# Reordering the vector work behind the last scan, the first gate and up products, and the low halves of h

### What is the reference?

```python
def reference(x, ctx_1024, ...):
    x = x + ssm(ctx_1024, layernorm(x), ...)       # selective scan, 16 states, gated by silu(z)
    x = x + ffn(layernorm(x), lut, gate_idx, up_idx, down_idx)
    return x

def ffn(x, lut, gate_idx, up_idx, down_idx):       # x: tokens x 512, INTER = 1376, 16 entries in lut
    gate = einsum('bsh,oh->bso', x, lut[gate_idx])
    up   = einsum('bsh,oh->bso', x, lut[up_idx])
    h = silu(gate) * up
    return einsum('bsh,oh->bso', h, lut[down_idx])
```

### What does the change do?

The lowest bit of the second tree block moves between the two token tiles; the three masks and pair seven of the first block move behind the first normalized tile; bit and pair seven of the third block move behind the splits. Eight table products, whose result is not used, run on TensorE after the accumulations. The first part of block 0 multiplies all high parts before all low parts, and waits for each on its own. The low parts of h of blocks 0 to 9 are computed on VectorE instead of GpSimd, one tree block later.

```diff
+        WARM_TURN = 8
...
 (GpSimd)
             for j in range(TREE):
                 low_down(j)
-                for i in GATES[j]:
-                    low_h(i)
...
 (VectorE, in select(j, i))
-                if i == 0 and j + 2 < TREE:
+                if i == 0 and j:
+                    for k in GATES[j - 1]:
+                        low_h(k)
+                if i == 0 and j and j + 2 < TREE:
                     lowest_bit(j + 2)
                     line_seven(j + 2)
...
-            def last_low_h(j):
+            def low_h(j):
                 r = rows(j)
                 dve.wait_ge(S["hhi_ready"], j + 1)
                 dve.tensor_tensor(h_lo[0:r, j, :], q_gate[0:r, j % RING, :], h_hi[0:r, j, :], ALU.subtract)\
-                    .then_inc(S["last_low"], 1)
+                    .then_inc(S["hlo_ready"], 1)
...
             lowest_bit(0)
-            line_seven(0)
-            lowest_bit(1)
-            for i in range(3):
-                mask(0, i)
...
                 dve.tensor_scalar(nsc[:, 1, tt:tt + 1], mv2[:, tt, 0:1], -1.0, None, ALU.mult)\
                     .then_inc(S["fin_stat"], 1)
+                if tt == 0:
+                    lowest_bit(1)
...
                                   ALU.add, ALU.mult).then_inc(S["xn_ready"], 1)
+                if tt == 0:
+                    for i in range(3):
+                        mask(0, i)
+                    line_seven(0)
             select(0, 0)
...
             line_seven(1)
+            lowest_bit(2)
+            line_seven(2)
             for j in range(TREE):
                 for i in range(1 if j == 0 else 0, 3):
                     select(j, i)
                 for i in GATES[j]:
                     gate(i)
+            for i in GATES[TREE - 1]:
+                low_h(i)
             for i in GATES[TREE]:
                 gate(i)
-                last_low_h(i)
+                low_h(i)
...
 (TensorE)
             pe.wait_ge(S["accd_done"], TT)
+            for _ in range(WARM_TURN):
+                pe.matmul(bank[GU_BANK[0]][:], table[:, 0, :], table[:, 0:4, :].rearrange("p q c -> p (q c)"),
+                          start=True, stop=True)
...
-                    for g in range(KG):
+                    both = ((xt_hi, S["xhi_ready"]), (xt_lo, S["xlo_ready"]))
+                    if j == 0 and part == 0:
+                        order = [(g, i) for i in range(2) for g in range(KG)]
+                    else:
+                        order = [(g, i) for g in range(KG) for i in range(2)]
+                    for k, (g, i) in enumerate(order):
+                        v, ready = both[i]
                         if j == 0 and part == 0:
-                            pe.wait_ge(S["xlo_ready"], g // 2 + 1)
-                        for i, v in enumerate((xt_hi, xt_lo)):
-                            m = pe.matmul(bank[GU_BANK[j % 4]][0:r, part * TO:(part + 1) * TO],
-                                          w_gu[:, c0 + g * r:c0 + (g + 1) * r], v[:, g, :],
-                                          start=(g == 0 and i == 0), stop=(g == KG - 1 and i == 1))
+                            pe.wait_ge(ready, g // 2 + 1)
+                        m = pe.matmul(bank[GU_BANK[j % 4]][0:r, part * TO:(part + 1) * TO],
+                                      w_gu[:, c0 + g * r:c0 + (g + 1) * r], v[:, g, :],
+                                      start=(k == 0), stop=(k == 2 * KG - 1))
```

More of the change, by code:

```diff
@@ L183, in mamba_ffn @@
             bit0_ready masks_ready pairs_act line_seven picked level wdhi_ready wdlo_ready gu_ready tanh_ready q_ready
-            hs_ready hhi_ready hlo_ready last_low dn_ready out_ready out_stored""".split()
+            hs_ready hhi_ready hlo_ready dn_ready out_ready out_stored""".split()
         S = {name: sem(name) for name in names}
@@ L966, in down_waits @@
             def down_waits(j):
[L967 to L970, removed]
+                pe.wait_ge(S["hlo_ready"], j + 1)
                 if j >= JD:
```

### What does the profiler show before the change?

How to read it: one execution, slowest core, us unless ns; L and a number is a source line. 1 busy time by engine, 2 the same in 40 slices (tenths; PEclk the granted TensorE clock), 3 DMA queues, 4 the chain that set the end, 5 groups by cost and what they waited for, 6 DMA issues and landing times.

```text
span 260.4 us, 3284 instructions; the slowest of 8 cores (255.7 to 260.4 us)
## 1 busy us (share of the span) xinstructions
PE 216.1 (83%) x1077; PEld 115.4 (44%) x1077; DVE 235.3 (90%) x438; ACT 188.5 (72%) x301; POOL 119.6 (46%) x68
## 2 busy tenths in 40 slices
PE   7995896289898798879887986898805899999995
PEld 2441243035343343334343444443405688778771
DVE  0698899999999999999999999999999899999912
ACT  1228899646988868986788686999993599887210
POOL 0200640545627753884487358744711056445430
PEclk9999779559999999999999999899975699999999
DMA  6484276204638766779776559895100000000002
GB/s 128 110 247 128 65 226 163 81 0 78 211 116 236 184 131 194 176 167 220 188 199 156 133 133 255 176 168 110 46 0 0 4 1 3 0 0 3 0 0 81
DMA packets 13120, 29.39 MB, mean 113 GB/s; under 512 B 4368, under 2 KB 4752, under 8 KB 13104
## 3 DMA queue, kind: packets, MB, share of 16 engines
q1 hardware_dynamic: 8160, 21.40, 28.5%
q0 software_dynamic: 2016, 7.60, 15.8%
q10 hardware_dynamic: 2928, 0.19, 1.0%
HBM read 22.60 MB, written 0.56 MB: 89 GB/s over the span
## 4 chain that ended last, share of the span: by engine, by line
DVE 54%; PE 28%; issue 7%; DMA 7%; ACT 2%; SPq 1%; POOL 0%; DVEq 0%
DVE plane L617 23%; DVE h L704 21%; PE bank L952 15%; PE bank L847 5%; PE bank L961 5%; DMA idx_in<-in_idx_gu 4%; DMA win_sb<-in_win_t 3%; ACT idx_s L400 1%; PE bank L874 1%; DVE delta L671 1%; DVE pair L751 1%; DVE h L697 1%; DVE delta L675 1%; DVE du L682 1%; PE bank L917 1%
## 5 line engine op out<-in xcount | busy, mean ns | idle before, releaser
L847 PE MATMUL bank<-plane,table 128*128 128x512 f16 (+1 forms) x432 | 106.9, 391 | 0.2 <-DVE plane L617 0.2
L314 POOL TENSOR_TENSOR h<-du,b_rows 128x2048 f32<-128x2048 f32 x15 | 67.8, 4519 | 58.8 <-DVE plane L617 45.9
L617 DVE TENSOR_SCALAR plane<-idx_s 128x1024 f16<-128x1024 int16 (+1 forms) x216 | 74.6, 420 | 2.5 <-ACT idx_s L400 2.5
L704 DVE TENSOR_TENSOR_SCAN h<-bank,h 128x512 f32<-128x512 f32 x64 | 73.0, 1202 | 0.0
L847 PEld LDWEIGHTS bank<-plane,table 128*128 128x128 f16 x432 | 42.3, 100 | 58.8 <-DVE plane L617 21.6
L409 ACT ACTIVATE bank<-delta,neg_a 128x512 f32<-128x512 f32 x64 | 41.8, 688 | 8.7 <-DVE h L704 8.7
L917 PE MATMUL bank<-consts,h 128*128 128x128 f32 x128 | 25.8, 302 | 25.1 <-DVE h L704 24.8
L952 PE MATMUL bank<-xt_hi,w_gu 128*128 128x256 f16 (+1 forms) x176 | 40.2, 279 | 1.4 <-DVE xt_lo L816 1.4
L952 PE MATMUL bank<-xt_lo,w_gu 128*128 128x256 f16 (+1 forms) x176 | 40.2, 278 | 0.0
L388 ACT CAST w_gu<-bank 128x512 f16<-128x512 f32 (+1 forms) x44 | 24.5, 581 | 13.5 <-PE bank L847 13.2
L400 ACT ACTIVATE idx_s<-idx_in,consts 128x1024 int16<-128x1024 int32 (+1 forms) x27 | 30.9, 1143 | 3.4 <-DMA idx_in<-in_idx_gu 1.9
(11 more groups left out here) (110 smaller groups left out, 207.0 us busy)
## 6 DMA issues: line engine op xcount, KB each, us to landing
idx_in<-in_idx_gu SPq DMA_DIRECT2D x20, 512.0 KB, 4.2
b_rows<-b_scratch SPq DMA_DIRECT2D x8, 512.0 KB, 5.4
acc_d<-y_part POOLq DMA_DIRECT2D x7, 512.0 KB, 7.1
z_t<-y_part POOLq DMA_DIRECT2D x6, 512.0 KB, 6.4
idx_in<-in_idx_dn SPq DMA_DIRECT2D x10, 256.0 KB, 6.2
xg_sb<-in_x_gate SPq DMA_DIRECT2D x1, 1024.0 KB, 9.0
idx_d<-in_idx_dn POOLq DMA_DIRECT2D x1, 768.0 KB, 9.9
idx_in<-in_idx_gu SPq DMA_DIRECT2D x2, 384.0 KB, 3.3
```

Source lines behind the costliest of these rows:

```text
L314: pool.tensor_tensor(h[:, n % HSLOTS], du[:], b_rows[:, g % 2, n % GRP:n % GRP + 1, :].to_broadcast([P, ET, L]), ALU.mult).then_inc(S["db_ ...
L617: dve.tensor_scalar(plane[:, s % 2, q, 0:w], idx_s[:, s % 2, 0:w], float(q), None, ALU.is_equal).then_inc(S["planes_ready"], 1)
L704: dve.tensor_tensor_scan(h[:, n % HSLOTS, et, :], decay_bank(n, et)[:], h[:, n % HSLOTS, et, :], 0.0, ALU.mult, ALU.add).then_inc(S["scan_ ...
L847: m = pe.matmul(bank[DEC_BANK[k % 3]][:, 0:w], table[:, q, :], plane[:, s % 2, q, c:c + w], start=(q == 0), stop=(q == PLANES - 1))
```

### How fast was the old version?

| what | before |
|---|---|
| time, median of 3 | 261.86 us (261.73 to 262.37) |
| profiled execution: its time, span of the slowest core | 262.19 us, 260.4 us |
| spans of the eight cores | 255.7 to 260.4 us |
| busy over the span: TensorE, VectorE, ScalarE, GpSimd | 83%, 90%, 72%, 46% |
| last scan ends | 188.47 us |
| granted TensorE clock, 195 to 205 us and 210 to 250 us | 0.50 and 1.00 |
| transposes of the normalized x on TensorE | 197.92 to 201.57 us |
| one `lowest_bit`, one `line_seven` on VectorE | 0.29 us, 0.55 us |
| normalization of the first token tile on VectorE (L810) | 0.80 us |
| last product ends | 257.25 us |

### What was expected?

VectorE was taken to bound the chain from the last scan to the first gate product, then TensorE from 202.93 us. The terms summed to up to 2.5 us, taken as 2.1: 259.8 us, range 258.6 to 261.4.

### Did it help?

Change in run time: -0.95%.

The changed kernel takes 259.54 us (median of 4, 259.26 to 260.10) against 262.12 us (261.73 to 262.47) of the kernel before: ratio 0.9905, interval 0.9880 to 0.9929, some 2.5 us faster. The profiled execution took 259.71 us; its slowest core is core 6, with a span of 257.9 us.

A forecast was written before the change was run, and what follows sets the result against it.

The forecast's parts named there:

- TensorE is the limit from the first product on, and VectorE has room for the low parts of h: Gate products onward: TensorE limits from 202.93 us; VectorE absorbs about ten times 0.42 us, working only 1.97 us in 245-250 us.
- VectorE's chain gives 1.2 us at its head, loses most of it to masks and pair seven behind the first tile, and gains 0.7 us behind the selection: Last scan to low splits: accumulation 1.2 us earlier, second tile only 0.3 us earlier, 0.7 us bit and pair removed.
- The filler products make the clock full before the transposes, and so win back the 1.6 us lost at half clock: Ahead of the transposes: fillers busy TensorE from about 193.4 us, so full clock there recovers 1.64 us in the first products.
- The first products run with gaps and the clock may fall again: First gate products: gaps under the new order may drop the clock, giving back up to 1.6 us.
- The loss of 1.64 us on the slowest core: First 160 products before the change: 19.09 us, against 3.49 us per 32 at full clock; 1.64 us counted lost at half clock.

### Why was the prediction right in its size and wrong in one cause?

The kernel became 2.5 us faster (259.54 against 262.12 us, ratio 0.9905, 0.9880 to 0.9929) for two reasons. The shorter chain on VectorE brings the first low products forward by 1.4 us on every core. The first eight high products, which now run ahead of the low ones, bring 0.2 us, and they fill a gap in which TensorE stood still and in which three of eight cores missed or lost the full clock; in the profiled execution of the kernel before the two slowest cores were among them, and there that is worth another 1.1 us. The sum is 2.7 us on those cores. Each part alone gives less time, by medians: with the new vector order and the low parts of h on VectorE alone the kernel took 260.54 us, with the new product order alone 260.80 us, where the kernel before took 261.32 us beside them. In the first, four of eight cores still lose to the clock; the gain of the second is not clear of noise in the time (ratio 0.9974, 0.9933 to 1.0015), so that the 1.1 us rest on the stretches of profiled executions. How often the slowest core of the kernel before has that loss is not shown.

- **TensorE is the limit from the first product on, and VectorE has room for the low parts of h: right.** After the change TensorE is busy without a pause from 205 to 250 us on the slowest core. The low parts cost VectorE 0.49 us each (0.42 forecast), 4.6 us in all, and with them put back on GpSimd the stretch from the last transpose of h to the last product stayed at 65.24 to 65.28 us on all cores. This part of the change is worth nothing here.

- **VectorE's chain gives 1.2 us at its head, loses most of it to masks and pair seven behind the first tile, and gains 0.7 us behind the selection, 1.0 us in all: right in kind, too cautious in size.** The accumulation starts 0.53 us behind the last scan instead of 1.88 us, 1.35 us earlier. The second tile is normalized 0.61 us earlier (0.3 us forecast), as the inserted work outlasts GpSimd's power by 0.54 us and not 0.7 to 0.9 us. Together with bit and pair taken from between selection and low parts, the low parts start 12.2 us behind the last scan instead of 13.6 us. With the old vector order put back the stretch grew from 65.26 us to between 66.65 and 66.69 us on seven cores; with the new vector order and the low parts of h on VectorE as the only changes, the four cores that had the full clock showed 65.48 to 65.49 us, where such cores of the kernel before showed 66.85 to 66.91 us. Both ways: 1.4 us.

- **The filler products make the clock full before the transposes, and so win back the 1.6 us lost at half clock: wrong.** This is the step that failed. On the slowest core the fillers ran from 193.52 us, and the clock was still 0.50 at 199 us, when most of the transposes were over; on four of the eight cores it did rise before the transposes, on the other four only in them. It made no difference to the time: without the fillers the kernel took 259.00 us (ratio to before 0.9915), with 65.24 to 65.30 us on all cores: they are not needed. Alone, in the kernel before, they made it slower (ratio 1.0043, 1.0013 to 1.0072): the clock rose earlier, TensorE finished the transposes earlier, stood still for 2.27 to 2.75 us, and the clock fell again on all eight cores, on seven with the first products already running and on one 0.5 us ahead of them. That the size came out is partly luck: the prediction credited the clock to the fillers, and counted the new order of the products, which won it back, as a risk to it.

- **What won the clock back is the order of the products, as far as the profiled executions show.** In the kernel before, the first product waited for the first low part, and TensorE idled 1.3 to 1.7 us behind the transposes. Five cores had the clock up by the first product and kept it (66.9 us of stretch); on two it had not risen (68.0 us), on one it fell shortly after (68.4 us). With the product order alone changed, high products begin as the transposes end, and all eight cores show 66.64 to 66.70 us. With the vector order alone, where 1.1 to 1.4 us of idle time remain, four of eight cores still lose 1.2 to 1.65 us. Idle time behind the transposes and loss go together over the eight profiles. With none or 0.1 us, no core out of eight loses in the changed kernel, in it without the fillers, in it with the low parts of h on GpSimd, and with the product order alone; one core does with the fillers and the longer vector chain together. With 1.1 to 1.4 us four cores lose, with 1.3 to 1.7 us three, with 2.27 to 2.75 us eight.

- **The first products run with gaps and the clock may fall again: not so in the changed kernel, but possible.** None of its eight cores lost it. With the longer vector chain and the fillers together one core did, at 203.5 us, with TensorE idle for 0.77 us between high and low products; that kernel took 261.66 us, as long as the kernel before beside it (261.68 us). Three other cores with 0.64 to 0.75 us of idle time there kept the clock. With the same product order in the kernel before, without fillers, the high products started later or ran slower and passed into the low ones without a pause on all cores, and no core lost; so the fillers open this gap. What the other executions did is open.

- **The loss of 1.64 us on the slowest core was read as a property of the kernel.** It was one of three cores out of eight that had a loss, and not all of the 1.64 us was the clock's: on core 2 of the same execution, at full clock, the same 160 products took 18.04 us, as the first of them wait for the low parts. That leaves 1.05 us for the clock, where the prediction counted all 1.64 us. The profile page shows the slowest core alone; the stretch of each core would have shown, ahead of any change, 66.9 us on five cores and 68.0 to 68.4 us on three, and so that two effects were to be forecast, one for all cores and one for some.

Among the cores of the kernel before the clock rose in the transposes on some and, on two, only 3 us into the products. The Trainium skill, "TensorE: Matmul & The Clock Gate", Part 1 (the HAM clock gate), says that the gate's windows run freely, so that the moment of a change differs from run to run; the trace agrees from core to core. The Trainium skill, same page, Part 4 (PE-mode transpose), says that the full clock does not engage for transposes. This trace differs: on core 0 of the kernel before TensorE did nothing but 16 transposes of fp32 values from 194.76 to 198.11 us, and the clock rose in them, at about 197.7 us. The measurement decides. Windows of that core:

```profile
191.00:194.00 3.00, 0.00 (x0) 0.50 0.00 0
194.00:195.00 1.00, 0.24 (x1) 0.50 0.00 0
...
196.00:197.00 1.00, 1.00 (x7) 0.50 0.00 0
197.00:198.00 1.00, 1.00 (x7) 0.66 0.00 0
198.00:199.00 1.00, 0.11 (x2) 1.00 0.00 0
```

### What carries over to other kernels?

Fill an idle gap ahead of a TensorE-bound stage with work that is already there, here the products of the operand half that is ready first; filler work ahead of the gap did not help here, as the gap comes behind it, and alone it made the gap longer. Compare the same stage on all cores before pricing it: a loss that the slowest core shows may be a matter of chance on some cores, and guarding against it counts in the time where the slowest core has it. Take vector work that nothing waits for yet out of the chain (1.4 us here) even if TensorE looks like the limit over the span: what counts is the wait that ends last where the stage begins.

### What did the runs show of the hardware that was not expected?

- The granted clock fell when TensorE was already at work again: with the fillers alone, TensorE stood still for 2.27 to 2.75 us on all eight cores, and on seven of them the clock went to 0.50 with the first products under way (on core 3 the products began at 198.84 us, and the clock was 0.50 from 198.9 to 202.3 us).
- A late clock is free where products wait for operands: in the changed kernel without the fillers the clock of one core rose only at 202.0 us, 2.3 us after its first high product, and its stretch was 65.24 us, that of the others 65.25 to 65.30 us.
- GpSimd needs 1.57 us for a low part of h that VectorE does in 0.49 us, and while it does so VectorE's selections take 2783 and 1416 ns instead of 2695 and 1305 ns.
